# A fused retention and expert layer: later loads held for the first weights, the experts' split moved, one rotary product moved

**Profile.** The page is one execution under the profiler, slowest core; times in us unless marked ns, Lnnn a source line. Parts: engine busy times, 40 slices in busy tenths (PEclk is TensorE's granted clock), DMA queues, the critical chain, the costliest instruction groups (busy, mean ns, idle before and its releaser), DMA issues.

```text
span 134.0 us, 3604 instructions
## 1 busy us (share of the span) xinstructions
PE 128.3 (96%) x1359; PEld 101.3 (76%) x1359; DVE 104.5 (78%) x335; ACT 71.0 (53%) x138; POOL 45.0 (34%) x64
## 2 busy tenths in 40 slices
PE   5989999999999999999999999999999999999991
PEld 5977888989889886797686668866566656789991
DVE  3889999999989989839989942999646444498783
ACT  3459978546665248743462676227637444445240
POOL 6624599381847021609331350840020000000000
PEclk9999999999999999999999999999999999999999
DMA  3999900000000000284000004940069300000022
GB/s 96 309 371 326 346 26 5 0 5 2 5 0 5 0 5 0 92 361 188 0 0 5 0 5 152 393 165 0 5 199 397 116 0 0 0 0 0 0 86 78
DMA packets 8661, 12.53 MB, mean 94 GB/s; under 512 B 1298, under 2 KB 5676, under 8 KB 8644
## 3 DMA queue, kind: packets, MB, share of 16 engines
q1 hardware_dynamic: 7940, 11.71, 25.2%
q10 hardware_dynamic: 704, 0.59, 1.5%
HBM read 11.20 MB, written 1.10 MB: 92 GB/s over the span
## 4 chain that ended last, share of the span: by engine, by line
PE 86%; DVE 4%; DMA 4%; ACT 2%; issue 2%; ACTq 1%; DVEq 0%
PE bY L1294 18%; PE bU L1118 10%; PE bU L1119 8%; PE bU L1120 8%; PE bA L1194 6%; PE bA L1267 5%; PE bA L1162 4%; PE bU L1213 4%; DMA W<-wqkvg 4%; PE bU L1204 2%; PE bA L1188 2%; PE bU L1154 2%; PE bM L1239 1%; PE bM L1213 1%; PE bM L1233 1%
## 5 line engine op out<-in xcount | busy, mean ns | idle before, releaser
L517 ACT ACTIVATE HB<-bU,UB 128x512 f32<-128x512 f32 x36 | 24.7, 687 | 29.3 <-PE bU L1120 28.5
L1294 PE MATMUL bY<-HG,DW 128*128 128x512 f32 x48 | 24.6, 594 | 0.0
L1118 PE MATMUL bU<-XH,UWH 128*128 128x512 f32 x36 | 22.9, 635 | 0.0
L906 DVE TENSOR_TENSOR HG<-CB,HB 128x512 f32<-128x512 f32 x24 | 15.8, 684 | 5.8 <-ACT HB L517 4.2
L363 POOL TENSOR_TENSOR RR<-SS,NHALF 128x8 f32<-128x8 f32 x8 | 13.1, 1641 | 18.5 <-DVE SS L794 18.5
L1119 PE MATMUL bU<-XL,UWH 128*128 128x512 f32 x36 | 14.2, 395 | 0.0
L1120 PE MATMUL bU<-XH,UWL 128*128 128x512 f32 x36 | 14.2, 394 | 0.0
L775 DVE TENSOR_TENSOR SC<-bA,MASK 128x512 f32<-128x512 f32 x16 | 10.2, 678 | 1.9 <-PE bA L1162 1.9
L377 POOL TENSOR_SCALAR VE<-MV 128x2 f32<-128x2 f32 x8 | 2.4, 303 | 25.2 <-DVE MV L819 25.2
L1118 PE MATMUL bU<-WH,XH 128*128 128x256 f32 x34 | 10.5, 308 | 0.1
L1118 PEld LDWEIGHTS bU<-XH,UWH 128*128 128x128 f32 x36 | 6.8, 189 | 4.6 <-issue 4.1
(11 more groups left out here) (177 smaller groups left out, 303.5 us busy)
## 6 DMA issues: line engine op xcount, KB each, us to landing
CB<-scratch SPq DMA_DIRECT2D x12, 512.0 KB, 5.7
ROT<-rotary_tables SPq DMA_DIRECT2D x8, 256.0 KB, 4.7
X<-x SPq DMA_DIRECT2D x7, 128.0 KB, 5.0
out<-OUT SPq DMA_DIRECT2D x7, 128.0 KB, 3.0
UW<-upw SPq DMA_DIRECT2D x1, 576.0 KB, 5.3
DW<-dnw SPq DMA_DIRECT2D x1, 576.0 KB, 4.4
W<-wqkvg ACTq DMA_DIRECT2D x1, 256.0 KB, 4.7
W<-wqkvg ACTq DMA_DIRECT2D x1, 128.0 KB, 2.9
```

The lines of the kernel that those rows point to most:

```text
L517: act.activation(HB[:, k, :], bU[(g * (E + 1) + k) % 2][:, :], ACT.Silu, bias=UB[:, e:e + 1]).then_inc(hid.sem, 1)
L906: dve.tensor_tensor(HG[:, k % RING, :], CB[:, k - 1, :], HB[:, k, :], ALU.mult).then_inc(gated.sem, 1)
L1118: pe.matmul(out_, ah, bh, start=start, stop=False)
L1294: pe.matmul(bY[:, :], DW[:, e * P:(e + 1) * P], HB[:, 0, :] if k == 0 else HG[:, k % RING, :], start=(k == 0), stop=(k == E)).then_inc(dow ...
```

**Timings so far.**

- time, median of three runs: 135.61 us (135.55 to 136.55)
- the profiled execution's own time: 135.79 us
- its span: 134.0 us
- TensorE busy: 128.3 us, 96%
- VectorE busy: 104.5 us, 78%
- ScalarE busy: 71.0 us, 53%
- GpSimd busy: 45.0 us, 34%
- TensorE in the chain that ended last: 86%
- transfers on that chain, of the weights W: 4%
- granted clock of TensorE: 1.00 in every stretch

**Computes.**

```python
x = x + attn(layernorm(x))
    # q, k = rotary(x @ Wq.T), rotary(x @ Wk.T);  v = x @ Wv.T
    # o = ((q k^T / sqrt(32)) * decay_mask) v;  o * rsqrt(mean(o*o) + eps) * g_norm_w
    # (o * silu(x @ Wg.T)) @ Wo.T
x = x + ffn(layernorm(x))
    # comb: softmax of x @ gate_w.T, the two largest, renormalised
    # y = sum_e comb_e * (silu(x @ up_w[e] + up_b[e]) @ down_w[e] + down_b[e])
    # shared = silu(x @ sh_up_w + sh_up_b) @ sh_down_w + sh_down_b;  return y + shared
```

**Change tried.** SyncE waits for the first weights before it issues the first rotary table and all that follows. The experts' up and gate weights are rounded by ScalarE after the gates of pair (2,1) instead of after the third input's rounding, and GpSimd subtracts after the output norm of pair (0,1), ahead of `rstd2(0, 0)`. VectorE makes the first rotary product ahead of the statistics of pair (1,0).

```diff
 # SyncE
             load_first_x(sp, 0)
             load_x(sp, 1)
+            sp.wait_ge(ld_w[0].sem, 16)
             load_rotary(0)
             load_x(sp, 2)
             load_rotary(1)
 # GpSimd
             rstd1(1, 1)
             fold_norm()
-            low_experts()
             rstd1(2, 0)
...
             rms(0, 1)
             normalize_out(0, 1)
+            low_experts()
             rstd2(0, 0)
             rms(1, 0)
 # ScalarE
             x1_hi(1, 0)
-            split_experts()
             x1_norm(1, 1)
...
             gates(2, 0)
             gates(2, 1)
+            split_experts()
             squares(1, 0)
             transposed_out(0, 1)
 # VectorE
             x1_lo(0, 1)
+            rotary(0, 0)
             stats1(1, 0)
-            rotary(0, 0)
             x1_bias(1, 0)
             stats1(1, 1)
             rotate(0, 0)
```

**Forecast.** The prediction took TensorE to bound the kernel, busy 128.3 of 134.0 us. It summed 135.61 + 0.5 (early) + 1.9 (late) to about 138.0 us, range 136.5 to 139.4.

**Effect.** Change in run time: +2.7%.

The changed kernel takes 139.6 us (median of six runs, 138.75 to 140.12), the kernel before 135.82 us beside it: a ratio of 1.0267, 95% interval 1.0236 to 1.0299. It is 3.8 us slower, and the profiled spans differ by as much: 137.8 against 134.0 us.

The account below looks back on a forecast made before the run.

Parts of the forecast that it names:

- The late term: Experts' split after the gates ending at 31.60 us: VectorE waits for GpSimd's deviation, TensorE for the residual add; +1.9 us.
- The early term: Before the first pair's scores: weights arriving sooner against VectorE waiting for GpSimd in its new order; net about +0.5 us.
- the rotary product's new place: VectorE's early order: the bias follows its own statistics, so VectorE waits for GpSimd's reciprocal deviation about 1.1 us.
- The saving on the loads: Ahead of the first gate projection: second weights land before ScalarE needs them, so about 0.65 us comes off.
- nothing is given back later: After the late loss at the state product: TensorE is dense afterwards, so none of the lost time is recovered.

**Why the prediction was right in direction and too low.**

The forecast was 138.0 us, 136.5 to 139.4, slower with a chance of 0.78. Measured were 139.6 us against 135.82: slower, and 0.2 us above the range.

**The main cause.** In its new place GpSimd's subtraction of the experts' weights (2.64 us) stops VectorE for over 2 us at a point where TensorE soon needs VectorE's results. From the transposes of pair (1,1) to the router's first product TensorE takes 18.33 us instead of 16.23, so 2.10 of the 3.8 us are lost there. With the experts' split alone put back, that stretch was 16.23 us again and the kernel took 136.95 us, against 136.18 us for the kernel before on the same chip. The other 1.69 us are lost ahead of this stretch.

**The late term, 1.9 us: the size was right, the way only partly.** The forecast had VectorE wait for the second norm's reciprocal deviation, which stands behind the subtraction in GpSimd's list, and TensorE for the residual add. In the changed kernel VectorE was stopped three steps sooner: a bias of two elements, started 0.09 us behind the subtraction, took 2.57 us instead of 0.15 and ended with it. TensorE therefore waited 1.20 us for the gated output behind that bias, and only 0.30 us for the residual add. Either way suffices. With that bias moved out of the way the kernel still took 139.61 us, because VectorE then waited 2.10 us for the deviation, and TensorE 1.60 us for the residual add, as forecast. With the subtraction moved behind the deviation it took 138.61 us, because the normalisation was held for 2.64 us. With the subtraction begun 2.7 us sooner it took 138.77 us, because a rotation was held for 2.80 us. The last two lose 1.9 and 1.8 us on the stretch (18.09 and 18.04 us). So the subtraction costs in every place tried in this stretch, by GpSimd's order or by holding a step of VectorE; the forecast named the first way and not the second. ScalarE's late rounding is not needed for the loss: with the subtraction begun 2.7 us sooner, ScalarE was done with the rounding and idle for 0.91 us before its squares, and the 1.8 us were lost all the same.

The held steps are a product of two tiles in SBUF, the memory that holds the kernel's tiles, a sum of two tiles in SBUF, and a normalisation of one tile from SBUF to SBUF. Before the change the same subtraction ran from 15.06 to 17.73 us beside masks of scores (0.6 us each) and statistics (0.47 us), which read at most one tile in SBUF, and none was held (VectorE's timeline of the kernel before):

```profile
15.25 1.25 DVE L775 TENSOR_TENSOR SC<-bA,MASK 128x512 f32<-128x512 f32 x2
16.42 0.47 DVE L701 BATCH_NORM_STATS2 ST<-X 128x6 f32<-128x128 f32 x2
```

The Trainium skill, "SBUF — State Buffer", section "Who interferes with whom", has VectorE and GpSimd share a pair of ports: a VectorE step with two inputs in SBUF, or one in a mode that uses both ports, blocks for the whole of a GpSimd step that reads SBUF and began first. The trace agrees: 2.57 us held beside a subtraction of 2.64 us. Which mode the normalisation ran in, no run here shows.

**The early term, forecast +0.5 us, was the step that failed: it measured +1.69 us,** read as TensorE's lag at the transposes of pair (1,1), behind the kernel before. The forecast took 0.65 us saved on the weights and about 1.1 us lost on the rotary product's new place. Both causes are in the trace: the weights were rounded 0.77 us sooner, VectorE waited 1.14 us for GpSimd's deviation, and the first rotated pair reached TensorE at 12.75 instead of 11.90 us, after a wait of 1.64 us. What the forecast put at nothing is the clock. Behind this wait the granted clock was 0.50 between 14 and 16 us and 1.00 again from 18, and the scores took 1.24 instead of 0.73 us; TensorE's lag grew from 0.65 us at the scores to 1.75 at the next transposes. The kernel with the subtraction moved behind the deviation has the same steps up to that point, and there the clock stayed at 1.00: its lag at the transposes of pair (1,1) was 0.60 us, near the forecast. Of the 1.09 us between the two, 0.23 were there before the clock fell (first transposes at 12.75 and 12.52 us), so by these two executions the clock is worth an estimated 0.9 us. A test of the clock alone gives less: with six idle products put into the wait it stayed at 1.00 and the transposes of pair (0,1) started 1.04 us sooner, of which 0.56 were left at those of pair (1,1); that kernel took 139.08 us, some 0.5 us less, by intervals that overlap. The Trainium skill, "TensorE: Matmul & The Clock Gate", Part 1, calls the throttled state the default and has activity release it; the trace agrees as far as the fall came behind a wait.

**The saving on the loads** was counted as 0.65 us; it came, and did not last where the later loads were waited for. SyncE's wait for the first weights holds back everything behind it. With the late split and the old rotary order, the 0.6 us gained by 11.3 us had turned into a lag of 0.14 us at the transposes of pair (1,1), after a wait of 0.67 us for the fifth chunk. With the two-element bias moved out of the subtraction's way, an execution with the clock at 1.00 in this part waited 0.67 us for that chunk and lagged 1.30 us, against 0.60 us with the subtraction moved behind the deviation, where that wait was absent. Alone, SyncE's wait made the kernel slower, 137.22 us: ScalarE waited 2.44 us for the experts' weights and VectorE 1.92 us for the fifth chunk.

**Confirmed:** nothing is given back later. From the router's first product to the end both kernels take 91.4 us.

**Open:** why the clock falls in some executions and not in others. The same wait of 1.64 us left it at 1.00 in the profiled execution with the split put back. The kernels ran on several chips, and the changed kernel was not run again beside its variants, so a difference between chips is not excluded. The rotary product's new place was not run without the held-back loads, so its own cost is not isolated.

**What to carry to other kernels.**

Before a bulk GpSimd step is moved into an idle stretch of GpSimd, look at what VectorE does in that stretch: here steps that read two SBUF tiles, and a normalisation from SBUF to SBUF, stood still until its end, while statistics and sums over one tile did not, and moving the one held step only passed the wait to the next. A step that fills the time between a producer on another engine and its consumer is of use where it stands; moving it ahead turns a hidden latency into a wait. A wait put ahead of a row of loads delays the last of them nearly as much as the first (here the first rotary table was issued at 4.04 instead of 1.70 us, the experts' down weights at 12.89 instead of 10.73), so every consumer of the row has to be looked at, not only the one that it is meant to help.

**What the hardware showed that was not expected.**

- A VectorE step of 128x2 elements took 2.57 us beside a GpSimd subtraction of 2.64 us; its median is 0.15. A normalisation pair (2.64 us, 0.59 before) and a rotation (2.80 us, 0.68 before) were held in the same way.
- A single wait of 1.64 us on TensorE was followed by a granted clock of 0.50 for some 3 us. With the same wait in another kernel, and with one of 1.77 us in a third, the clock stayed at 1.00; with the bias step moved it fell only behind a later wait of 1.60 us, so the fall is not tied to one place. In the changed kernel, five of six executions had a mean clock of 0.984 to 0.988 and took 139.5 us or more; the sixth, at 0.996, took 138.75.
